# First loads issued by SyncE and ScalarE; batch 1 squared and scaled on GpSimd, batch 0 scaled within the angle table

**Trace summary.** How to read it: one execution, slowest core, us unless ns; L and a number is a source line. 1 busy time by engine, 2 the same in 40 slices (tenths; PEclk the granted TensorE clock), 3 DMA queues, 4 the chain that set the end, 5 groups by cost and what they waited for, 6 DMA issues and landing times.

```text
span 121.3 us, 2246 instructions
## 1 busy us (share of the span) xinstructions
PE 115.2 (95%) x830; PEld 89.3 (74%) x830; DVE 76.4 (63%) x158; ACT 58.6 (48%) x114; POOL 48.8 (40%) x69
## 2 busy tenths in 40 slices
PE   6968999999999999999999999999999999999991
PEld 6845686877777655888888888866888888888880
DVE  2869776878985649399910794776366453255282
ACT  4594666787787878994041368830111101101100
POOL 1026579696776781999999800000000000000000
PEclk9999999999999999999999999999999999999999
DMA  2899991000000000000000000000400000000004
GB/s 59 233 295 373 393 382 52 3 0 5 3 5 0 5 0 3 0 0 5 0 0 0 0 0 0 0 0 5 173 0 0 0 0 0 0 3 0 0 0 173
DMA packets 5210, 6.58 MB, mean 54 GB/s; under 512 B 720, under 2 KB 3152, under 8 KB 5200
## 3 DMA queue, kind: packets, MB, share of 16 engines
q1 hardware_dynamic: 5056, 6.44, 15.6%
q10 hardware_dynamic: 144, 0.00, 0.1%
HBM read 5.40 MB, written 1.05 MB: 53 GB/s over the span
## 4 chain that ended last, share of the span: by engine, by line
PE 83%; DMA 5%; DVE 3%; SPq 3%; issue 2%; ACT 1%; POOL 0%
PE r_banks L234 12%; PE r_banks L235 12%; PE r_banks L236 12%; PE x_bank L234 7%; PE x_bank L236 7%; PE x_bank L235 6%; DMA tw_s<-in_tw 5%; PE r_banks L316 4%; PE x_bank L357 3%; PE y_bank L299 2%; PE r_banks L331 2%; PE x_bank L288 2%; PE v_bank L357 2%; PE y_bank L323 1%; SPq L211 1%
## 5 line engine op out<-in xcount | busy, mean ns | idle before, releaser
L786 DVE TENSOR_TENSOR act<-r_banks,gate 128x512 f32<-128x512 f32 x16 | 11.0, 688 | 24.6 <-PE r_banks L236 21.8
L603 ACT ACTIVATE gate<-r_banks 128x512 f32<-128x512 f32 x16 | 9.3, 595 | 30.9 <-PE r_banks L236 24.3
L234 PE MATMUL r_banks<-h_h,w_h 128*128 128x512 f32 x60 | 23.8, 396 | 0.0
L235 PE MATMUL r_banks<-h_l,w_h 128*128 128x512 f32 x60 | 23.7, 395 | 0.0
L236 PE MATMUL r_banks<-h_h,w_l 128*128 128x512 f32 x60 | 23.6, 394 | 0.0
L902 POOL TENSOR_TENSOR w_l<-w_s,w_h 128x512 fp32r<-128x512 f32 x12 | 16.5, 1398 | 2.6 <-DVE h_l L777 2.6
L790 DVE TENSOR_TENSOR act_l<-act,act_h 128x512 fp32r<-128x512 f32 x16 | 13.5, 841 | 0.5
L236 PEld LDWEIGHTS r_banks<-h_h,w_l 128*128 128x128 f32 x60 | 11.3, 188 | 2.8
L234 PEld LDWEIGHTS r_banks<-h_h,w_h 128*128 128x128 f32 x60 | 11.3, 188 | 2.7
L235 PEld LDWEIGHTS r_banks<-h_l,w_h 128*128 128x128 f32 x60 | 11.3, 188 | 2.7
L750 DVE TENSOR_REDUCE top<-r_banks 128x4 f32<-128x512 f32 (+1 forms) x15 | 10.2, 721 | 2.8 <-issue 1.5
(11 more groups left out here) (162 smaller groups left out, 216.9 us busy)
## 6 DMA issues: line engine op xcount, KB each, us to landing
w_s<-in_weights SPq DMA_DIRECT2D x13, 256.0 KB, 6.8
x<-in_x_t SPq DMA_DIRECT2D x3, 256.0 KB, 6.1
out_t<-x SPq DMA_DIRECT2D x3, 256.0 KB, 2.0
tw_s<-in_tw SPq DMA_DIRECT2D x2, 256.0 KB, 4.5
wqkv_s<-in_wqkv SPq DMA_DIRECT2D x1, 320.0 KB, 4.7
x<-in_x_t SPq DMA_DIRECT2D x2, 128.0 KB, 2.6
out_t<-x SPq DMA_DIRECT2D x2, 128.0 KB, 1.8
ident<-in_consts SPq DMA_DIRECT2D x1, 64.0 KB, 4.9
```

The lines of the kernel that those rows point to most:

```text
L234: pe.matmul(dst, wh, xh, start=first, stop=False)
L235: pe.matmul(dst, wh, xl, start=False, stop=False)
L603: nc.scalar.activation(gate[:, n % 2, :], r_banks[:, n % 2, :], ACT.Silu).then_inc(g_free, 1)
L786: ve.tensor_tensor(act[:, n % 2, :], r_banks[:, 2 + n % 2, :], gate[:, n % 2, :], ALU.mult).then_inc(u_free, 1)
```

**Old kernel.**

| what | value |
|---|---|
| median of 3 runs | 123.51 us (123.43 to 123.67) |
| the profiled execution, its own time | 123.25 us |
| its span in the trace | 121.3 us |
| PE busy (share of the span) | 115.2 us (95%) |
| DVE busy | 76.4 us (63%) |
| ACT busy | 58.6 us (48%) |
| POOL busy | 48.8 us (40%) |
| chain that ended last, by engine | PE 83%, DMA 5%, DVE 3%, SPq 3%, issue 2% |
| mean granted TensorE clock | 1.0 |

**Reference program.**

```python
def ada_rms(x, t, w, tw):
    n = x * jax.lax.rsqrt(jnp.mean(jnp.square(x), axis=-1, keepdims=True) + EPS)
    scale = t @ tw.T
    return n * (w * (1.0 + scale))[:, None, :]
...
h = ada_rms(x, time_emb, ln1_w, ln1_tw)
q = (h @ Wq.T)...; k = (h @ Wk.T)...; v = (h @ Wv.T)...
q = apply_rope(q, pos_ids); k = apply_rope(k, pos_ids)
scores = jnp.einsum('bkgsd,bktd->bkgst', qg, k) / jnp.sqrt(jnp.float32(HD))
attn = jax.nn.softmax(scores, axis=-1)
ctx = jnp.einsum('bkgst,bktd->bkgsd', attn, v)
x = res + ctx @ Wo.T
res = x
h = ada_rms(x, time_emb, ln2_w, ln2_tw)
mlp = jax.nn.silu(h @ Wg.T) * (h @ Wu.T) @ Wd.T
return res + mlp
```

**Patch.** ScalarE issues the loads of x for batches 0 and 1, behind that of the positions; SyncE issues the rest, with the identity ahead of x of batches 2 and 3. GpSimd squares batch 1 (before: ScalarE) and scales it by `gain1` (before: VectorE). VectorE makes `gain1` ahead of the two steps that wrap the angles, scales batch 0 in two halves, one ahead of each of those steps, and takes `pick` from the identity behind the rotations of batches 0 and 1. ScalarE starts the first two sine passes one step of the table earlier, and TensorE waits for each half of batch 0. The new semaphores' names and their allocation are left out.

```diff
...
                 sp.dma_start(x[:, :, r], xd[:, :, r]).then_inc(ld_x[n], 16)
 
             sp.dma_start(small[:, :], smalls).then_inc(ld_small, 16)
-            load_x(0, toks(0))
             sp.dma_start(tw1_s[:, :, :], tw1.rearrange("(k p) n -> p k n", p=P)).then_inc(ld_tw1, 16)
-            load_x(1, toks(1))
             sp.dma_start(wqkv_s[:, :, :], wqkv.rearrange("(k p) n -> p k n", p=P)).then_inc(ld_wqkv, 16)
+            sp.dma_start(ident[:, :], consts[:, C_IDENT:C_IDENT + P]).then_inc(ld_ident, 16)
             load_x(2, toks(2, 2))
-            sp.dma_start(ident[:, :], consts[:, C_IDENT:C_IDENT + P]).then_inc(ld_ident, 16)
             sp.dma_start(tw2_s[:, :, :], tw2.rearrange("(k p) n -> p k n", p=P)).then_inc(ld_tw2, 16)
             load_x(3, toks(4, 2))
             load_x(4, toks(6, 2))
...
 
             def first_squares(n):
                 for i, b in enumerate(ss1_batches[n]):
-                    if n < 2:
-                        pe.wait_ge(sq_ready, n + 1)
+                    if n == 0:
+                        pe.wait_ge(sq_ready, 1)
+                    elif n == 1:
+                        pe.wait_ge(sqb1_ready, 1)
                     else:
                         pe.wait_ge(sqsum_ready, b // 2)
                     ks = range(KT) if n < 2 else range(1)
...
                 mm.then_inc(ss_done, 1)
 
             def project(b, ks=range(KT)):
-                if b < 2:
-                    pe.wait_ge(norm_ready, b + 1)
-                elif b < 4:
+                if b == 1:
+                    pe.wait_ge(norm1_ready, 1)
+                elif 2 <= b < 4:
                     pe.wait_ge(norm_late_ready, b // 2)
                 if b >= 2:
                     last = b - 1 if b > 4 else b - 2
...
                     mm.then_inc(qkv_done, 1)
                     return
                 for k in ks:
+                    if b == 0:
+                        pe.wait_ge(norm0_ready, k + 1)
                     mm = pe.matmul(qkv_bank(b)[:, 0:QKV], norm[:, k, toks(b)], wqkv_s[:, k, :], start=k == 0, stop=k == KT - 1)
                     if k == KT - 1:
                         mm.then_inc(qkv_done, 1)
...
         @block.scalar
         def _(act_e):
             act_e.dma_start(pos_i[:, :], pos).then_inc(ld_pos, 16)
+            xd = x_t.rearrange("(k p) n -> p k n", p=P)
+            for b in range(2):
+                act_e.dma_start(x[:, :, toks(b)], xd[:, :, toks(b)]).then_inc(ld_x[b], 16)
 
             def copy(dst, src):
                 return nc.scalar.activation(dst, src, ACT.Copy)
...
             square_x(0)
             act_e.wait_ge(eps_ready, 2)
             root1(0)
-            square_x(1)
             nc.scalar.preload_act_table_set(SIN_TABLE)
-            act_e.wait_ge(tab_step, TAB_STEPS)
+            act_e.wait_ge(tab_step, TAB_STEPS - 1)
             nc.scalar.activation(trig[:, :, 0, :], wrap[:, 0, :, :], ACT.Sin, scale=-1.0).then_inc(trig_ready, 1)
             nc.scalar.activation(trig[:, :, 1, :], wrap[:, 0, :, :], ACT.Sin).then_inc(trig_ready, 1)
+            act_e.wait_ge(tab_step, TAB_STEPS)
             nc.scalar.activation(trig[:, :, 2, :], wrap[:, 1, :, :], ACT.Sin, scale=-1.0, bias=half_pi[:, 0:1]).then_inc(trig_ready, 1)
             nc.scalar.preload_act_table_set(EXP_TABLE)
             root1(1)
...
                     ve.tensor_scalar(dst[:, k, :], src[:, k * S:k * S + B], 1.0, small[:, c_ln + k:c_ln + k + 1],
                                      ALU.add, ALU.mult).then_inc(ready, 1)
 
-            def scale_x(b):
-                dve.wait_ge(ld_x[b], 16)
-                dve.wait_ge(gain1_ready, KT)
-                ve.tensor_tensor(norm[:, :, toks(b)], x[:, :, toks(b)], gain1[:, :, b:b + 1].to_broadcast([P, KT, S]),
-                                 ALU.mult).then_inc(norm_ready, 1)
+            def scale_x0(k):
+                dve.wait_ge(ld_x[0], 16)
+                dve.wait_ge(gain1_ready, k + 1)
+                ve.tensor_tensor(norm[:, k, toks(0)], x[:, k, toks(0)], gain1[:, k, 0:1].to_broadcast([P, S]),
+                                 ALU.mult).then_inc(norm0_ready, 1)
 
             def scale_turn(n):
                 r = slice(ss1_batches[n][0], ss1_batches[n][-1] + 1)
...
             take_turns(COARSE)
             count_turns(1.0 / TWO_PI)
             take_turns(1.0)
+            gain(v_bank, C_LN1, gain1, scale1_done, 1, gain1_ready)
+            scale_x0(0)
             ve.tensor_scalar(wrap[:, 0, :, :], angle[:, :, :], PI_LOW, -PI_LOW, ALU.min, ALU.max).then_inc(tab_step, 1)
+            scale_x0(1)
             ve.scalar_tensor_tensor(out=wrap[:, 1, :, :], in0=angle[:, :, :], scalar=-1.0, in1=angle[:, :, :],
                                     op0=ALU.mult, op1=ALU.max).then_inc(tab_step, 1)
             assert table[0] + 2 == TAB_STEPS
-            gain(v_bank, C_LN1, gain1, scale1_done, 1, gain1_ready)
-            scale_x(0)
-            scale_x(1)
             scale_turn(0)
+            rotate(0)
+            scale_turn(1)
+            rotate(1)
             dve.wait_ge(ld_ident, 16)
             ve.tensor_reduce(pick[:, :], ident[:, :].rearrange("p (j q g) -> p g j q", j=RG, g=KT)[:, :, :, 0:2],
                              AX.XY, ALU.max).then_inc(pick_ready, 1)
-            rotate(0)
-            scale_turn(1)
-            rotate(1)
             gain(v_bank, C_LN2, gain2, scale2_done, 1, gain2_ready)
             maxima(0)
             scale_turn(2)
...
                 gp.tensor_tensor(square_l[:, :], square2[:, 0, :], square_h[:, :].bitcast(F32), ALU.subtract).then_inc(sq2l_ready, 1)
 
             def add_squares(p):
-                pool.wait_ge(sq_ready, p + 2)
+                pool.wait_ge(sq_ready, p + 1)
                 r = toks(2 * p, 2)
                 gp.tensor_tensor(square[:, 0, r], square[:, 0, r], square[:, 1, r], ALU.add).then_inc(sqsum_ready, 1)
 
+            pool.wait_ge(ld_x[1], 16)
+            gp.tensor_tensor(square[:, :, toks(1)], x[:, :, toks(1)], x[:, :, toks(1)], ALU.mult).then_inc(sqb1_ready, 1)
             pool.wait_ge(gain1_ready, KT)
+            gp.tensor_tensor(norm[:, :, toks(1)], x[:, :, toks(1)], gain1[:, :, 1:2].to_broadcast([P, KT, S]), ALU.mult).then_inc(norm1_ready, 1)
             scale_x(1)
             pool.wait_ge(turn_ready, 2)
             add_squares(1)
...
```

More of the change, by code:

```diff
@@ L148, in block_program @@
         sq_ready, sqsum_ready, ss_done, ln1_ready, rstd1_ready = sem("sq_ready"), sem("sqsum_ready"), sem("ss_done"), sem("ln1_ready"), sem("rstd1_ready")
-        turn_ready = sem("turn_ready")
-        norm_ready, norm_late_ready = sem("norm_ready"), sem("norm_late_ready")
+        turn_ready, sqb1_ready, norm0_ready, norm1_ready = sem("turn_ready"), sem("sqb1_ready"), sem("norm0_ready"), sem("norm1_ready")
+        norm_late_ready = sem("norm_late_ready")
         qkv_done, sin_ready, cos_ready = sem("qkv_done"), sem("sin_ready"), sem("cos_ready")
```

**Forecast.** The prediction took TensorE's waits for loads in the first 12 us, through the second modulation table, as the bound; transposes 0.65 us earlier, nearly all carried over, gave 123.5 - 0.6 = 122.9 us, range 122.3 to 123.6.

**Effect.** Slower: a run takes 1.8% more time than it did.

The changed kernel took 125.39 us in the median of 4 runs (125.17 to 126.27), the kernel before in the same comparison 123.47 us (122.81 to 123.67): the ratio is 1.0178 with a 95% interval of 1.0125 to 1.0231. The change makes the kernel slower by about 1.9 us; the forecast was 0.6 us faster. The profiled execution took 125.53 us; its span is 123.3 us, against 121.3 us before.

The account below looks back on a forecast made before the run.

Parts of the forecast that it names:

- The second modulation table would land about 0.7 us earlier: First 12 us, TensorE waiting for loads: table issued about 1.0 us earlier, landing near 9.4 us instead of 10.06 us.
- Both inputs allow transposes 0.65 us earlier: Batch 0's transposes, behind the second table's matmuls and rotated rows (near 9.9 us), start near 10.5 us.
- The slower end: Two load queues side by side: batch 0's x or second table 0.6 us later, giving 124.1 us; slower had chance 0.10.
- Batch 1's scaling leaves VectorE and makes its way shorter: With batch 0 halved ahead of the wraps, first projection starts near 6.8 us instead of 7.39 us.
- Everything behind the transposes carries over: Later work hangs on the transposes through TensorE's chain; nearly all of 0.65 us carries over, counted as 0.6 us.

**Why the prediction was wrong.**

The main cause of the measured loss is that x of batch 0, put on ScalarE's queue, lands 1.4 us later. With all loads put back on SyncE in the old order and the rest of the change kept, the kernel took 123.73 us against 123.26 us (ratio 1.0014, 0.9973 to 1.0055); with the loads alone moved it took 125.59 us (ratio 1.0136, 1.0024 to 1.0248). The changed kernel took 125.39 us. The late landing does its damage through two things behind it, TensorE's lower speed and a collision of GpSimd with VectorE.

- **The second modulation table would land about 0.7 us earlier, as SyncE issues it two slots sooner.** The mechanism was right and the size too small: it was issued at 3.13 us instead of 4.20 us and landed by 8.0 us instead of 10.06 us. But it bought nothing, since TensorE came to it only at 12.46 us.
- **Both inputs allow transposes 0.65 us earlier.** This is the step that failed. It had the first half of batch 0 written near 6.8 us, which took the gain to be as early as before, and named only the projection's weights as a condition (they landed in time, at 1.64 + 4.3 = 5.94 us). But the gain (the norm's factor per feature) hangs on TensorE's order: the squares of batch 0 first, then the first modulation. Batch 0's x, issued at the same 1.17 us, was squared at 4.94 us instead of 3.53 us, because SyncE's loads now ran beside it, the first table and the projection weights ahead. So the gain came at 8.45 us instead of 6.31 us, the first half was written at 9.07 us, and the transposes started 2.37 us later instead of 0.65 us earlier. With SyncE held back until batch 0 had landed, batch 0 was squared at 3.52 us on the same queue. The Trainium skill says in "DMA: Bandwidth & Descriptors", section "Issuing engines are not separate DMA queues", that transfers from several issuing engines run on the same 16 DMA engines and interleave; the trace agrees, with a landing of 3.75 us beside SyncE's loads.
- **The slower end was told, but its price was one landing.** The prediction named a late batch 0 on two parallel queues as the way to a slower end and gave it 0.6 us, as if a late start only moved the work. It expected the weight chunks to be in the way, but SyncE issued those only from 4.67 us on. TensorE was idle for 1.06 us behind its warm-ups and ran the squares and the first modulation at the lower level: 1.22 and 1.91 us instead of 0.66 and 1.13 us. The rise to the higher level is recorded at 10.12 us, against 3.96 us before. With 11 warm-ups instead of 7 the squares took 0.71 us, the transposes came 1.07 us earlier, and the kernel took 124.56 us (ratio 1.0119, 1.0082 to 1.0156).
- **Batch 1's scaling leaves VectorE and makes its way shorter.** The prediction counted the work that VectorE lost, not the neighbour that it got. GpSimd's scalings ran at the same time as VectorE's wrap and second half of batch 0, which took 0.64 and 1.14 us instead of 0.22 and 0.28 us, the durations seen when GpSimd waited. With GpSimd held back behind these steps, and nothing else altered, the kernel took 124.45 us (ratio 1.0044, 0.9995 to 1.0093), in executions from 123.08 to 126.43 us. In "SBUF — State Buffer", section "Who interferes with whom", the Trainium skill says that a VectorE operation with two SBUF inputs contends with a GpSimd operation that reads SBUF, as does one in a mode with two ports, and that the ports they share are an exclusive lock; the trace agrees, as the two VectorE steps start just behind GpSimd's and end 0.08 and 0.15 us behind them. In which mode the wrap ran no row shows.
- **Everything behind the transposes carries over.** That held in the main: 2.37 us there became 2.05 us at VectorE's last addition and about 1.9 us in the medians.

With 11 warm-ups and GpSimd waiting, the kernel took 123.35 us against 123.53 us (ratio 1.0008, 0.9968 to 1.0048), with batch 0 as late as in the changed kernel. So the two consequences carry nearly all of the loss. How they divide it is read from one trace each, and stays rough. Why TensorE's rise came so late stays open: the 1.06 us of idle time went ahead of it, but with SyncE held back there was none behind the warm-ups, and the squares still took 1.08 us.

**What to carry to other kernels.**

Before a transfer goes to a second queue, ask which transfers now run beside it: the sum of the loads may be done sooner while the one that the first step waits for is later, here 4.94 us instead of 3.53 us. Let warm-ups reach to the first real work, since a late operand can cost its lateness and then a stretch at the lower speed; here that helped, but the rise did not come at a fixed point. Warm-ups that run past the operand delay it in turn. When work moves to GpSimd, look at which VectorE steps will run beside it, and in which order the two are released; a collision that a load had kept apart comes back when that load is moved.

**What the runs showed of the hardware that was not expected.**

- The same SBUF-to-SBUF step of VectorE takes 0.22 or 0.64 us (128x128, float32), and another 0.28 or 1.14 us, by whether GpSimd's operation had started just before it. VectorE's work on PSUM beside GpSimd kept its time: the first multiplication of batch 0's rotation took 0.46 us with GpSimd idle (the changed kernel) and 0.46 us beside its 1.04 us scaling (with 11 warm-ups and GpSimd waiting).
- The column of the granted clock read 1.00 while the same weight loads took 333 ns instead of 192 ns. The traces' clock records begin only with the first rise, and the column counts what is ahead of it as full, so it alone does not show the lower level at a kernel's start.
- TensorE's rise did not come at the same point each time. It is recorded at 3.96 us in the kernel before, at 4.50 us with the loads put back, at 6.33 us with 11 warm-ups and GpSimd waiting, and at 10.12 us in the changed kernel. In the first three TensorE was busy without a gap from the first warm-up to the rise; in the changed kernel the gap of 1.06 us went ahead of it. With SyncE held back, the squares followed the warm-ups at 4.14 us without a gap and still took 1.08 us, where they took 0.66 us at 4.06 us in the kernel before. Whether this makes part of the spread between executions was not tried.
